# A perceiver layer on one core: attention batches as hardware loops, loops without a prefetch hint, and a later hand-over between head groups

## The chip, the cores and the metric

The kernel runs on one NeuronCore of a Trainium2 chip. The core has five engines with a queue of instructions each: PE (TensorE, matrix multiplication; its weight loads are shown as PEld), DVE (VectorE), ACT (ScalarE), POOL (GpSimd) and SP (SyncE, which here only issues DMAs). The metric is the time of the whole kernel on the device in microseconds; lower is better. The kernel before takes 1385.38 us, the median of 3 runs (1383.72 to 1386.64).

## The reference

Eight sequences of 64 tokens with width 512 attend to a context of 1601 rows with 16 heads of 32, then pass a self-attention without softmax and a mixture of 8 experts (2 per token). Cut to what is computed:

```python
# 1: cross attention (B=8, S=64, LK=1601, H=16, HD=32)
n = layernorm(x)
q = heads(n @ q_w.T + q_b); k = heads(ctx @ k_w.T + k_b); v = heads(ctx @ v_w.T + v_b)
s = where(mask > 0, -inf, q @ k.T / sqrt(32))
x = x + unheads(softmax(s) @ v)
# 2: attention without softmax
n = layernorm(x); x = x + ((n @ W_q.T) @ n.T) @ n
# 3: experts (E=8, D=512, F=2048, top 2 by softmax of the two best logits)
n = layernorm(x)
for e in range(8):
    x = x + cw[:, e:e+1] * (relu(n @ w1[e] + b1[e]) @ w2[e] + b2[e])
```

Inputs and outputs are fp32.

## The kernel before

Every matrix product is three fp32r products: each operand is split into a high part (rounded by ACT or POOL) and a low part (the difference, by DVE or POOL), and hi*hi, hi*lo and lo*hi are added up in PSUM. Such a triple is what `products` issues (line 714 of the profile).

**The attention stage** takes the eight batches one after the other. `steps_of` writes out by hand the order of one batch's work, and PE, ACT and DVE each walk through the same list (`body`), which in the kernel before is unrolled for all eight batches. A batch has two halves (`h`), each for two groups of four heads. The kinds of step are: `s`, scores of one head pair for a quarter of the context (line 752), drained by DVE with mask and row maximum (1126); `e`, exponentials on ACT (554); `v`, two context tiles of values (714), drained by ACT and DVE; `k`, one piece of keys for the next half or the next batch (714, twelve matmuls with 402 columns), drained by ACT (500) and DVE (1087); `t`, the first two transposes of probabilities (804); `w`, the rest of a group's transposes and its weighted values (817). There are eight `k` pieces in a half, numbered 0 to 7. The first `w` of a half stands in front of the pieces 6 and 7, the second behind them.

All groups share one PSUM bank for the weighted values, `pv`. At the end of a `w` step ACT copies part of it (`fold`, 567 and 568), DVE adds that to the rest into `summed` (`group_out`, 1150) and then adds the two low and high halves into `qT` with four small instructions (1157). PE may overwrite `pv` in the next `w` when the semaphore `pv_free` says so (`weigh`, line 813). Before the change `pv_free` rises with the second instruction of 1150, and `att_rows` with the last of 1157.

**Waits.** Waits stand in each engine's own queue. `own` waits and, where the value waited for is in a register (inside a hardware loop), puts a no-operation behind the wait. In a loop the values of all waits are computed by register instructions.

**The end.** Behind the last expert each engine reads a flag and branches over the code for crowded experts (`overflow`, line 323), which these inputs don't need.

Of the kernel before, what the change touches and what calls it, by code (L numbers as in the profile page):

```python
# [23 lines left out]
B, S, D = 8, 64, 512  # L24
# [12 lines left out]
E, F = 8, 2048  # L37
# [17 lines left out]
def steps_of(last):  # L55
    steps = []
    for h in range(2):
        v = [("v", h, j) for j in range((KT + 1) // 2)]
        k = [] if h and last else [("k", 1 - h, j) for j in range(2 * NKC)]
        s = [[("s", 4 * h + 2 * i + rt, j) for j in (2 * u, 2 * u + 1) for rt in range(2)]  # L60
             for i in range(2) for u in range(2)]
        e = [("e", 4 * h + r, 0) for r in range(4)]
        t, w = [("t", 2 * h, 0)], [("w", 2 * h, 0), ("w", 2 * h + 1, 0)]
        steps += s[0] + v[0:2] + s[1] + e[0:1] + v[2:3] + e[1:2] + v[3:4] + s[2] + v[4:6] + s[3] + e[2:3] + v[6:] + e[3:]
        if k:
            steps += k[:5] + t + k[5:6] + w[:1] + k[6:] + w[1:]
        else:
            steps += t + w
    return steps
# [91 lines left out]
def layer(nc, x, ctxT, mask, qwT, kwT, vwT, wqT, bias3, v_b, gate_w, gate_b, w1, b1, w2, b2, out):  # L161
    with ExitStack() as top:
        def sem(name):
            return top.enter_context(nc.semaphore(name))
# [113 lines left out]
        raw_nmx = sem("raw_row_maximum")  # L278
        nmx_done = sem("row_maximum_ready")
        exp_done = sem("row_exponentials_ready")  # L280
        folded_done, att_rows = sem("low_rows_moved"), sem("attention_rows_ready")
        pt_full, pt_hi, pt_lo = sem("probabilities_transposed"), sem("probabilities_hi"), sem("probabilities_lo")
        pt_used = sem("probabilities_used")
        pv_free = sem("weighted_values_drained")
# [25 lines left out]
        LASTB, LASTE = B - 1, E - 1  # L310
# [3 lines left out]
        def own(eng, sem, value):  # L314

            eng.wait_ge(sem, value)
            if not isinstance(value, int):
                eng.nop(nofuse=True)
# [11 lines left out]
        def _(sp):  # L330
            def load_chunk(b, k, first=False):
                if not first:
                    own(sp, c_lo, NKC * b + k - 1)
                src = ctxT[b:b + 1] if isinstance(b, int) else ctxT[bass.ds(b, 1)]
                sp.dma_start(raw[:, k % 2], src[:, :, k * CC:(k + 1) * CC].rearrange(
                    "o (c p) n -> p (o c) n", p=P)).then_inc(ld_raw[k % 2], 16)

            def load_mask(b):
                src = mask[b:b + 1, :] if isinstance(b, int) else mask[bass.ds(b, 1), :]
                sp.dma_start(pr[:, 0, 0:LK].bitcast(I32), src.broadcast_to([P, LK])).then_inc(ld_mask, 16)  # L340
# [16 lines left out]
                             ).then_inc(ld_vw, 16)  # L357
            load_mask(0)

            for b in range(LASTB):  # L360
                for k in range(NKC):
                    load_chunk(b + 1, k)
                own(sp, pt_full, NPT * b + 3 * TPH)
                load_mask(b + 1)
# [35 lines left out]
            def experts(ph):  # L400
                load_w1(ph, 0, 0, ph == 0)
                expert(ph, 0, ph == 0)
                with nc.Fori(1, LASTE, engines=(mybir.EngineType.SP,), hint_back_edge=True) as e:
                    expert(ph, e)
                expert(ph, LASTE, last=True)

            experts(0)
            overflow(sp, experts)
            sp.wait_ge(result_done, 1)
# [5 lines left out]
        def _(pool):  # L415
# [17 lines left out]
            pool.wait_ge(c_lo, 1)  # L433
            for k in range(1, NKC):
                ctx_lo(0, k)
            for b in range(1, B):
                for k in range(NKC):
                    ctx_lo(b, k)
            pool.wait_ge(c_lo, NKC * B)
# [34 lines left out]

            def experts(ph):
                expert(ph, 0, ph == 0)
                with nc.Fori(1, E, engines=(mybir.EngineType.Pool,), hint_back_edge=True) as e:
                    expert(ph, e)

            experts(0)  # L480
# [4 lines left out]
        def _(act):  # L485
# [98 lines left out]
                    if kind == "w":  # L584
                        fold(b, a)

            for b in range(LASTB):
                body(b)
            body(LASTB, True)
            act.wait_ge(pt_hi, NPT * B)  # L590
# [99 lines left out]
            def experts(ph):  # L690
                if ph:
                    w1_part(ph, 0, 0)
                gathered(E * ph)
                expert(ph, 0, ph == 0, first=True)
                with nc.Fori(1, LASTE, engines=(mybir.EngineType.Activation,), hint_back_edge=True) as e:
                    expert(ph, e)
                expert(ph, LASTE, last=True)
                outputs(E * ph + LASTE)
# [8 lines left out]
        def _(pe):  # L707
# [129 lines left out]
                    elif step[0] in "vsk":  # L837
                        item(b, last, step)

            for b in range(LASTB):  # L840
                body(b)
            body(LASTB, True)
            pe.sem_inc(att_over, 1)
# [164 lines left out]
            def experts(ph):  # L1008
                gather(E * ph)
                hidden(E * ph, 0, ph == 0)  # L1010
                if ph == 0:
                    turn_rows()
                expert(E * ph, first=True)
                with nc.Fori(1, LASTE, engines=(mybir.EngineType.PE,), hint_back_edge=True) as e:
                    expert(e + E * ph)
                expert(E * ph + LASTE, last=True)
                scatter(E * ph + LASTE)
# [7 lines left out]
        def _(dve):  # L1025
            steps = [0]
# [118 lines left out]
            def group_out(b, last, g):  # L1145

                own(dve, folded_done, 4 * b + g + 1)
                for rt in range(2):
                    rows = slice(2 * HD * rt, 2 * HD * (rt + 1))
                    ins = dve.tensor_tensor(summed[rows], pv[rows, rt * 2 * P:(rt + 1) * 2 * P], folded[rows], ALU.add)  # L1150
                ins.then_inc(pv_free, 1)
                dve.wait_ge(pv_free, 4 * b + g + 2)
                for a in range(HPC):
                    rows, cols = slice(HD * a, HD * (a + 1)), slice(S * (a % 2), S * (a % 2 + 1))
                    low = slice(P + S * (a % 2), P + S * (a % 2 + 1))
                    tok = slice(b * S, (b + 1) * S) if isinstance(b, int) else bass.ds(b * S, S)
                    ins = dve.tensor_tensor(qT[rows, g, tok], summed[rows, cols], summed[rows, low], ALU.add)
                ins.then_inc(att_rows, 1)

            def body(b, last=False):  # L1160
                for step in STEPS[last]:
# [25 lines left out]
            dve.sem_inc(pt_lo, PTD)  # L1187
            dve.sem_inc(pv_free, 1)
            dve.wait_ge(mask_done, 1)
            for b in range(LASTB):  # L1190
                body(b)
                dve.wait_ge(mask_done, b + 2)
            body(LASTB, True)
            dve.wait_ge(att_rows, 4 * B)
            dve.wait_ge(exp_done, 8 * B)
            for a in range(2):
                for odd in range(2):
# [162 lines left out]
            def experts(ph):  # L1360
                if ph:
                    w1_part(E * ph, 0)
                    picks(E * ph)
                    gathered(E * ph)
                expert(ph, 0, ph == 0, first=True)
                with nc.Fori(1, LASTE, engines=(mybir.EngineType.DVE,), hint_back_edge=True) as e:
                    expert(ph, e)
                expert(ph, LASTE, last=True)
                outputs(E * ph + LASTE)
                add_outputs(E * ph + LASTE, LASTE)  # L1370
                dve.wait_ge(y_out, TT * (E * (ph + 1) + 1))
# [62 lines left out]
```

## Time and profile before

| | |
|---|---|
| median of 3 runs | 1385.38 us (1383.72 to 1386.64) |
| profiled execution, its own time | 1383.72 us |
| its span | 1382.0 us |
| PE, PEld busy | 96%, 90% |
| DVE, ACT, POOL busy | 62%, 47%, 18% |
| mean granted TensorE clock | 0.981 |
| instruction fetch, PE's queue (q8) | 63 packets, 1.03 MB |
| instruction fetch, the other queue (q14) | 34 packets, 0.28 MB |

The span is the time between the first and the last recorded instruction; the profiled execution's own time is 1.72 us longer, and 1.66 us below the median. The attention stage lies between 54 and 919 us, the middle stage between 919 and 988 us, and the experts behind. Batches begin at 53.8 us and every 109.4 us from there. Durations of matmuls overlap: the time a row of matmuls takes is read from start to start.

### The profile page before, as it was taken

The numbers are of one execution on the slowest core, as the hardware profiler recorded it, in microseconds if no ns is written. First come the engines' busy times: TensorE is split into PE (matmuls) and PEld (weight loads), VectorE is DVE, ScalarE is ACT, GpSimd is POOL, SyncE is SP. The second block draws the span as 40 slices with busy tenths as digits, with TensorE's granted clock in tenths as the row PEclk, the third lists the DMA queues.
The fourth block names the chain that finished last, engine by engine and source line by source line (L and its number), as shares of the span: only waits on it lengthen the run. The fifth ranks groups of instructions, "written<-read, shape, count | busy, mean of one in ns | idle before, by whom it ended". The sixth has DMA issues, their size and how long they took to land.

```text
span 1382.0 us, 23942 instructions
## 1 busy us (share of the span) xinstructions
PE 1328.6 (96%) x9296; PEld 1239.0 (90%) x9296; DVE 854.6 (62%) x2116; ACT 643.4 (47%) x1064; POOL 248.2 (18%) x312
## 2 busy tenths in 40 slices
PE   6999999999999999999999999969899999999996
PEld 5699999999999999999999999957798898889985
DVE  5366656656566566566566665676566767667673
ACT  5345445545544634645544544343344544453451
POOL 3003003101200300400400300010122333333330
PEclk9999999999999999999999999988799999999999
DMA  7001201200200210120120100041164555555340
GB/s 275 19 1 51 74 1 43 82 1 26 99 1 1 78 46 1 51 74 1 50 74 1 51 25 1 1 164 62 63 214 152 182 182 179 182 176 189 126 152 33
DMA packets 57177, 109.97 MB, mean 80 GB/s; under 512 B 2532, under 2 KB 20080, under 8 KB 57080
## 3 DMA queue, kind: packets, MB, share of 16 engines
q1 hardware_dynamic: 57080, 108.66, 23.1%
q8 instruction: 63, 1.03, 0.3%
q14 instruction: 34, 0.28, 0.1%
HBM read 107.60 MB, written 1.05 MB: 79 GB/s over the span
## 4 chain that ended last, share of the span: by engine, by line
PE 93%; DVE 3%; ACT 1%; issue 1%; DMA 0%; POOL 0%; SPq 0%; DVEq 0%; ACTq 0%
PE work L714 32%; PE ptp L714 23%; PE ptp L970 11%; PE pv L817 6%; PE ptp L804 6%; PE work L752 6%; PE work L921 2%; PE work L721 1%; PE ptp L941 1%; PE pv L941 1%; PE ptp L721 1%; DVE pt L1141 1%; ACT pt L487 1%; DMA raw<-in_ctxT 0%; DVE xin L1058 0%
## 5 line engine op out<-in xcount | busy, mean ns | idle before, releaser
L714 PE MATMUL ptp<-vw_hi,cx_hi 128*128 128x256 f32 x832 | 241.7, 291 | 0.0
L430 POOL TENSOR_TENSOR cx_lo<-raw,cx_hi 128x1664 fp32r<-128x1664 f32 x31 | 117.8, 3801 | 677.4 <-ACT cx_hi L487 677.4
L714 PE MATMUL ptp<-vw_lo,cx_hi 128*128 128x256 f32 x832 | 235.1, 283 | 0.0
L714 PE MATMUL ptp<-vw_hi,cx_lo 128*128 128x256 f32 x832 | 235.0, 282 | 0.0
L714 PE MATMUL work<-cx_hi,kw_hi 128*128 128x402 f32 x512 | 179.4, 350 | 8.8 <-DVE cx_lo L1078 8.1
L714 PE MATMUL work<-cx_lo,kw_hi 128*128 128x402 f32 x512 | 178.5, 349 | 0.0
L714 PE MATMUL work<-cx_hi,kw_lo 128*128 128x402 f32 x512 | 177.7, 347 | 0.0
L714 PEld LDWEIGHTS ptp<-vw_hi,cx_hi 128*128 128x128 f32 x832 | 158.9, 191 | 16.8 <-issue 16.8
L1141 DVE TENSOR_TENSOR pt<-ptp,pt 128x512 fp32r<-128x512 f32 (+1 forms) x224 | 141.3, 649 | 34.7 <-ACT pt L487 31.2
L714 PEld LDWEIGHTS ptp<-vw_lo,cx_hi 128*128 128x128 f32 x832 | 159.1, 191 | 0.0
L714 PEld LDWEIGHTS ptp<-vw_hi,cx_lo 128*128 128x128 f32 x832 | 159.1, 191 | 0.0
L817 PE MATMUL pv<-pt,vv 128*128 128x256 f32 x832 | 151.0, 303 | 5.1 <-DVE pt L1141 3.3
L1087 DVE SCALAR_TENSOR_TENSOR kk_lo<-work,biasT,kk_hi 128x402 fp32r<-128x402 f32 x128 | 79.3, 634 | 119.5 <-ACT kk_hi L500 119.0
L487 ACT ACTIVATE pt<-ptp 128x512 fp32r<-128x512 f32 (+1 forms) x224 | 125.0, 566 | 49.5 <-PE ptp L804 46.3
L714 PE MATMUL work<-xg_hi,w_hi 128*128 128x192 f32 x512 | 140.5, 274 | 1.3 <-DVE xg_lo L1293 1.3
L472 POOL CAST h<-hf 128x128 fp32r<-128x128 f32 x128 | 91.8, 718 | 271.6 <-ACT hf L683 271.6
L714 PE MATMUL work<-xg_hi,w_lo 128*128 128x192 f32 x512 | 140.3, 274 | 0.0
L714 PE MATMUL work<-xg_lo,w_hi 128*128 128x192 f32 x512 | 140.2, 274 | 0.0
L554 ACT ACTIVATE pr<-pr,nmx 128x1608 f32<-128x1608 f32 x64 | 104.8, 1638 | 74.4 <-DVE nmx L1134 74.4
L500 ACT ACTIVATE kk_hi<-work,biasT 128x402 fp32r<-128x402 f32 x128 | 74.6, 596 | 133.9 <-PE work L714 133.2
L1126 DVE CUSTOM_DVE_ANT_0 pr<-work,negmask 128x402 f32<-128x402 f32 x256 | 134.0, 570 | 1.5 <-PE work L752 1.0
L1120 DVE TENSOR_TENSOR vv<-ptp,vv 128x256 fp32r<-128x256 f32 (+1 forms) x112 | 45.4, 405 | 144.0 <-ACT vv L487 143.5
(188 smaller groups left out, 2745.7 us busy)
## 6 DMA issues: line engine op xcount, KB each, us to landing
w1raw<-in_w SPq DMA_DIRECT2D x32, 1024.0 KB, 5.1
w2raw<-in_w SPq DMA_DIRECT2D x32, 1024.0 KB, 5.9
raw<-in_ctxT SPq DMA_DIRECT2D x32, 832.0 KB, 5.4
pr<-in_mask SPq DMA_DIRECT2D x8, 800.5 KB, 4.4
kwraw<-in_kwT SPq DMA_DIRECT2D x2, 512.0 KB, 4.7
xin<-in_x SPq DMA_DIRECT2D x1, 1024.0 KB, 9.2
qwraw<-in_qwT SPq DMA_DIRECT2D x1, 1024.0 KB, 7.9
pr<-in_vwT SPq DMA_DIRECT2D x2, 512.0 KB, 8.2
```

The lines of the kernel that those rows point to most:

```text
L430: pool.tensor_tensor(cx[1][:, :, sl], raw[:, k % 2], cx[0][:, :, sl].bitcast(F32), ALU.subtract).then_inc(c_lo, 1)
L472: pool.tensor_copy(hs[:, p % 2, f, LANES[0]], hf[:, f, 0:P])
L487: act.activation(dst, src, ACT.Copy).then_inc(signal, 1)
L554: act.activation(row, row, ACT.Exp, bias=nmx[:, r:r + 1], accum_out=total).then_inc(exp_done, 1)
L714: last = pe.matmul(dst, lhs(i, c), rhs(j, c), start=(c == 0 and (i, j) == (0, 0)), stop=(c == n - 1 and (i, j) == (1, 0)))
L752: ins = pe.matmul(work[bank_of(last, both[rt])][:, 0:KC], qbd[i][rows, cc, :], kk[j][rows, cc, k * KC:(k + 1) * KC], start=(i, j) == (0, 0 ...
L804: ins = pe.transpose(ptp[j % PTD][:, (2 * n + rt) * P:(2 * n + rt + 1) * P], pr[:, (2 * g + rt) % 4, (first + n) * P:(first + n + 1) * P], ...
L817: last = pe.matmul(pv[:, rt * 2 * P:(rt + 1) * 2 * P], vv[:, kt, g % 2, rt].rearrange("p a d -> p (a d)"), pt[:, j % PTD, n, rt].rearrange ...
L970: last = pe.matmul(yb[st][:], hs[:, s, f, i * P:(i + 1) * P], w2s[k][:, s, f], start=(p == 0 and f == 0 and (i, k) in ((0, 0), (2, 0))), s ...
L1087: dve.scalar_tensor_tensor(out=kk[1][:, m, sl], in0=work[bank][:, 0:KC], scalar=biasT[:, col:col + 1], in1=kk[0][:, m, sl].bitcast(F32), o ...
L1126: dve.tensor_tensor_reduce(pr[:, a % 4, sl], bank[:, 0:KC], negmask[:, sl], SCALE, LOWEST, ALU.add, ALU.max, smx[:, a, k:k + 1]).then_inc( ...
L1141: dve.tensor_tensor(pt[:, j % PTD, 0:n, :, 1, :], ptp[j % PTD][:, 0:n * 2 * P].rearrange("p (n r d) -> p n r d", n=n, r=2), pt[:, j % PTD, ...
```

## The change

Three things are changed. The seven first batches of the attention stage become one hardware loop on each of the five engines (the eighth stays written out), and all loops, those over experts too, are opened with the engine's own `Fori`, which has no prefetch hint. In `steps_of` the first transposes and the first `w` of a half stand one `k` piece later. And `pv_free` is raised by the last instruction of line 1157, where before it was the second of line 1150; a new semaphore, `summed_done`, takes its place between 1150 and 1157, and `att_rows` is gone.

```diff
@@ steps_of
         if k:
-            steps += k[:5] + t + k[5:6] + w[:1] + k[6:] + w[1:]
+            steps += k[:6] + t + k[6:7] + w[:1] + k[7:] + w[1:]
@@ SP, ACT, PE (and POOL, over 1 to 7, for ctx_lo)
-            for b in range(LASTB):
+            with pe.Fori(0, LASTB) as b:
                 body(b)
             body(LASTB, True)
@@ all five engines
-                with nc.Fori(1, LASTE, engines=(mybir.EngineType.PE,), hint_back_edge=True) as e:
+                with pe.Fori(1, LASTE) as e:
                     expert(e + E * ph)
@@ DVE, group_out
                     ins = dve.tensor_tensor(summed[rows], pv[rows, rt * 2 * P:(rt + 1) * 2 * P], folded[rows], ALU.add)
-                ins.then_inc(pv_free, 1)
-                dve.wait_ge(pv_free, 4 * b + g + 2)
+                ins.then_inc(summed_done, 1)
+                own(dve, summed_done, 4 * b + g + 1)
                 for a in range(HPC):
...
                     ins = dve.tensor_tensor(qT[rows, g, tok], summed[rows, cols], summed[rows, low], ALU.add)
-                ins.then_inc(att_rows, 1)
+                ins.then_inc(pv_free, 1)
@@ DVE
-            for b in range(LASTB):
+            with dve.Fori(0, LASTB) as b:
                 body(b)
                 dve.wait_ge(mask_done, b + 2)
             body(LASTB, True)
-            dve.wait_ge(att_rows, 4 * B)
+            dve.wait_ge(pv_free, 4 * B + 1)
```

DVE's queue shows the second and third part together. This is the latter part of a half, from the last `k` pieces (L1087) over the two `w` steps (L1141, one for each pair of context tiles) to the sums, before:

```order
L1087 SCALAR_TENSOR_TENSOR kk_lo<-work,biasT,kk_hi 128x402 x5
L1141 TENSOR_TENSOR pt<-ptp,pt 128x4x128 x2
L1087 SCALAR_TENSOR_TENSOR kk_lo<-work,biasT,kk_hi 128x402
L1141 TENSOR_TENSOR pt<-ptp,pt 128x4x128 x4
L1141 TENSOR_TENSOR pt<-ptp,pt 128x2x128
L1141 TENSOR_TENSOR pt<-ptp,pt 128x4x128 x2
L1150 TENSOR_TENSOR summed<-pv,folded 64x256 x2
L1157 TENSOR_TENSOR qT<-summed 32x64 x4
L1087 SCALAR_TENSOR_TENSOR kk_lo<-work,biasT,kk_hi 128x402 x2
L1141 TENSOR_TENSOR pt<-ptp,pt 128x4x128 x4
```

And this is DVE's queue of the changed kernel from the end of the first `w` step, inside the loop, where register instructions (REGISTER_ALU, ISA) compute what is waited for and where tokens lie:

```order
L1141 TENSOR_TENSOR pt<-ptp,pt 128x4x128
L316 ISA
L1150 TENSOR_TENSOR summed<-pv,folded 64x256 x2
L1157 ISA
L1157 TENSOR_TENSOR qT<-summed 32x64
L1157 ISA
L1157 TENSOR_TENSOR qT<-summed 32x64
L1157 ISA
L1157 TENSOR_TENSOR qT<-summed 32x64
L1157 ISA
L1157 TENSOR_TENSOR qT<-summed 32x64
L1113 REGISTER_ALU
```

After the sums one `k` piece is drained where before it were two, since piece 6 has moved ahead of the sums.

PE's queue ends a batch with the last weighted values and goes on with the next batch's scores. In the changed kernel the loop's branch stands between them:

```order
L811 REGISTER_ALU
L817 MATMUL pv<-pt,vv 128x256 x4
L811 REGISTER_ALU
L817 MATMUL pv<-pt,vv 128x256 x2
L840 REGISTER_ALU
L840 COMPARE_AND_BRANCH
```

The loop's body on PE has 901 instructions of the program, 808 of them matmuls, which the machine runs as a weight load and a multiplication each: 1,709 in all. The loop over experts has 353 with 321 matmuls, 674 in all (675 before, with the hint). On DVE the attention loop has 370 instructions, 98 of them register instructions, on ACT 199, one of them a load of the function table that now comes in every pass. Its head on PE before, and now:

```order
L1014 UNCONDITIONAL_BRANCH
L1014 BRANCH_PREFETCH_HINT
L1014 ISA
L952 ISA
L714 MATMUL work<-xg_hi,w_hi 128x192
```

```order
L1014 UNCONDITIONAL_BRANCH
L1014 ISA
L952 ISA
L714 MATMUL work<-xg_hi,w_hi 128x192
```

Only the hint is gone from the expert loop.

## Rows read from the trace of the kernel before

**Rows 1.** Page, span and busy time of each engine.
```profile
span 1382.0 us, 23942 instructions
PE 1328.6 (96%) x9296; PEld 1239.0 (90%) x9296; DVE 854.6 (62%) x2116; ACT 643.4 (47%) x1064; POOL 248.2 (18%) x312
```

**Rows 2.** Busy time by stretch: one batch, one pass over an expert; columns in the first line.
```profile
core 0: us, PE busy (x) PEld busy (x) DVE busy (x) ACT busy (x) POOL busy (x), PEclk, DMA share, GB/s
491.60:601.00 109.40, 109.06 (x810) 105.00 (x810) 67.28 (x193) 54.75 (x100) 15.21 (x4) 1.00 0.12 40
1083.90:1131.75 47.85, 47.85 (x323) 43.13 (x322) 33.19 (x55) 22.35 (x29) 15.56 (x32) 1.00 0.52 175
```

**Rows 3.** Waits of PE from 60 to 830 us: us in total, times, longest.
```profile
PE pv L817 <- DVE pt L1141: 2.4, 14, 0.2
```

**Rows 4.** PE, timeline around the first hand-over of pv in a half.
```profile
481.14 0.49 PE L817 MATMUL pv<-pt,vv 128*128 128x256 f32 x2
481.46 0.35 PE L714 MATMUL work<-cx_hi,kw_hi 128*128 128x402 f32 x1
...
485.87 0.60 PE L804 MATMUL ptp<-ident,pr 128*128 128x128 f32 x4
486.23 0.60 PE L817 MATMUL pv<-pt,vv 128*128 128x256 f32 x3
```

**Rows 5.** ACT and DVE, timelines of the same hand-over.
```profile
481.42 0.60 ACT L487 ACTIVATE pt<-ptp 128x512 fp32r<-128x512 f32 x1 [0.32 <-PE ptp L804]
482.04 0.38 ACT L567 ACTIVATE folded<-pv 64x256 f32<-64x256 f32 x1
...
482.84 0.86 DVE L1150 TENSOR_TENSOR summed<-pv,folded 64x256 f32<-64x256 f32 x2
483.74 0.91 DVE L1157 TENSOR_TENSOR qT<-summed 32x64 f32<-32x64 f32 x4
```

**Rows 6.** PE and DVE, timelines of the last half's hand-over, without a k piece.
```profile
912.32 0.86 DVE L1150 TENSOR_TENSOR summed<-pv,folded 64x256 f32<-64x256 f32 x2
...
913.32 0.35 PE L817 MATMUL pv<-pt,vv 128*128 128x256 f32 x1 [1.78 <-DVE summed L1150]
```

**Rows 7.** Line 1014, PE's loop over experts: ns min/median/max, first and last start.
```profile
L1014 PEldq BRANCH_PREFETCH_HINT  x6: 31/31/55, 1036.0 to 1275.6; - x6
L1014 PEldq FUSED_REGOPS  x6: 50/50/50, 1036.2 to 1275.7; - x6
...
L1014 PEldq COMPARE_BRANCH  x6: 88/228/267, 1083.9 to 1323.2; - x6
```

**Rows 8.** DMA queues by window: 491.6 to 601, then 1084 to 1323 us.
```profile
q8 instruction: 7, 0.11, 0.4%
...
q1 hardware_dynamic: 21087, 41.89, 51.4%
q14 instruction: 1, 0.01, 0.0%
```

**Rows 9.** Line 323, the branch over the overflow code, on PE and DVE.
```profile
L323 PEldq COMPARE_BRANCH  x1: 3584/3584/3584, 1372.1 to 1372.1; - x1
...
L323 DVEq COMPARE_BRANCH  x1: 82/82/82, 1374.3 to 1374.3; - x1
```

**Rows 10.** SP, timeline at the end; the store that DVE releases behind its branch.
```profile
1377.23 0.40 SPq L410 DMA_DIRECT2D out<-xs  x1
```

**Rows 11.** Busy time by stretch around PE's longest wait before the last transposes.
```profile
899.20:902.30 3.10, 0.05 (x1) 0.00 (x0) 1.69 (x10) 2.60 (x5) 0.00 (x0) 1.00 0.00 0
902.30:905.80 3.50, 3.42 (x16) 3.34 (x17) 1.38 (x2) 2.85 (x5) 0.00 (x0) 0.51 0.48 170
```

**Rows 12.** Busy time from the start to the first batch, and to the next fetch.
```profile
0.00:53.70 53.70, 37.49 (x145) 28.74 (x145) 25.78 (x40) 22.49 (x27) 13.01 (x13) 0.97 0.53 189
53.70:59.60 5.90, 5.82 (x50) 5.56 (x51) 2.78 (x11) 0.66 (x2) 0.00 (x0) 1.00 0.01 1
```

**Rows 13.** DMA queues from 60 to 61.5 us.
```profile
q8 instruction: 1, 0.02, 4.4%
```

**Rows 14.** DVE and ACT, timelines at the start of a batch.
```profile
494.26 1.00 DVE L1064 TENSOR_SCALAR negmask<-pr 128x1601 bf16<-128x1601 int32 x1
495.29 0.58 DVE L1126 CUSTOM_DVE_ANT_0 pr<-work,negmask 128x402 f32<-128x402 f32 x1
...
495.98 0.38 ACT L514 ACTIVATE vv<-ptp 128x256 fp32r<-128x256 f32 x1 [3.58 <-PE ptp L714]
```

More of the change, by code:

```diff
@@ L280, in layer @@
         exp_done = sem("row_exponentials_ready")
-        folded_done, att_rows = sem("low_rows_moved"), sem("attention_rows_ready")
+        folded_done, summed_done = sem("low_rows_moved"), sem("value_rows_summed")
         pt_full, pt_hi, pt_lo = sem("probabilities_transposed"), sem("probabilities_hi"), sem("probabilities_lo")
@@ L358, in _ @@
             load_mask(0)
-            for b in range(LASTB):
+            with sp.Fori(0, LASTB) as b:
                 for k in range(NKC):
@@ L402, in experts @@
                 expert(ph, 0, ph == 0)
-                with nc.Fori(1, LASTE, engines=(mybir.EngineType.SP,), hint_back_edge=True) as e:
+                with sp.Fori(1, LASTE) as e:
                     expert(ph, e)
@@ L435, in _ @@
                 ctx_lo(0, k)
-            for b in range(1, B):
+            with pool.Fori(1, B) as b:
                 for k in range(NKC):
@@ L476, in experts @@
                 expert(ph, 0, ph == 0)
-                with nc.Fori(1, E, engines=(mybir.EngineType.Pool,), hint_back_edge=True) as e:
+                with pool.Fori(1, E) as e:
                     expert(ph, e)
@@ L585, in body @@
                         fold(b, a)
-            for b in range(LASTB):
+            with act.Fori(0, LASTB) as b:
                 body(b)
@@ L694, in experts @@
                 expert(ph, 0, ph == 0, first=True)
-                with nc.Fori(1, LASTE, engines=(mybir.EngineType.Activation,), hint_back_edge=True) as e:
+                with act.Fori(1, LASTE) as e:
                     expert(ph, e)
@@ L838, in body @@
                         item(b, last, step)
-            for b in range(LASTB):
+            with pe.Fori(0, LASTB) as b:
                 body(b)
@@ L1189, in _ @@
             dve.wait_ge(mask_done, 1)
-            for b in range(LASTB):
+            with dve.Fori(0, LASTB) as b:
                 body(b)
@@ L1365, in experts @@
                 expert(ph, 0, ph == 0, first=True)
-                with nc.Fori(1, LASTE, engines=(mybir.EngineType.DVE,), hint_back_edge=True) as e:
+                with dve.Fori(1, LASTE) as e:
                     expert(ph, e)
```

## The prediction, made before the changed kernel ran

> **What bounds the kernel now.** I read the page first: PE is busy for 1328.6 of 1382.0 us, and the next engine, DVE, for 854.6 [rows 1]. Then the busy time by stretch, since the change lies in two stages: in a batch of the attention PE is busy for 109.06 of 109.40 us, in a pass over an expert for all of it, both at the full clock, 2.4 GHz, with DVE at 67.28 and 33.19 us [rows 2]. Then the waits: from 60 to 830 us, seven batches, PE waited 2.4 us in 14 pieces of at most 0.2 us, all at the last values of a second `w` step [rows 3]. So PE sets the end, and it has no slack: whatever makes it wait is paid in full, and nothing that speeds up another engine is worth more than those 2.4 us. The question for each part of the change is whether it opens a hole in PE's stream.
>
> **Part 1, `pv_free` later and one `k` piece less in front of the second `w`.** After the first `w` step of a half, PE does pieces 6 and 7 from 481.46 to 485.87, 2.205 us each, then a transpose step, and 0.36 us later it starts on `pv` at 486.23 [rows 4]. Meanwhile ACT folds from 482.04, DVE's 1150 runs from 482.84 to 483.70 and 1157 from 483.74 to 484.65 [rows 5]. Before, `pv` is free at 483.70, 2.5 us ahead of need. In the changed order only piece 7 lies between, so PE is ready at 481.46 + 2.205 + 0.36 = 484.03. With the old release that would still be in time. With the new one it is 484.65, and from the release to PE's start it takes 0.14 us: where no piece lies between, 1150 ends at 913.18 and PE starts at 913.32 [rows 6]. So PE starts at 484.79, a hole of 0.76 us. The register instructions and the no-operation that now stand around 1157 can lengthen that; a register instruction's record is 0.05 us [rows 7], three of them behind the wait make 0.15. I take 0.80 and keep 0.6 to 1.1. It happens in both halves of the seven batches and in the first of the eighth: 15 times, 12.0 us. In the last half 1157 lengthens an open wait of 1.78 us [rows 6] by its own 0.91 and a little: 1.0 us. **Sum 13.0 us** (10 to 18). What is queued behind PE's wait on `pv` is the rest of the group and all that follows.
>
> The transposes moved behind piece 5 gain nothing: no wait of PE on them is in the list [rows 3], only the 0.2 us pieces at the end of the second `w`, which depend on the last transpose there and stay. ACT and DVE see the same sequence around the first `w` as before (one piece between `t` and `w`). SP's mask load waits for transposes of the second half and so goes 2.2 us later, with the loads of context queued behind it; they are wanted in the latter half of the next batch.
>
> **Part 2, the attention loop on PE.** Register instructions: 81 are added to 808 matmuls. PE's queue runs ahead of the array, and in a pass over an expert that has such instructions PE is busy for all 47.85 us [rows 2]; I cost them at nothing, the cover being those queued matmuls. The branch is another matter. The trace has two prices for it. In the expert loop a taken branch is a record of 0.23 us and leaves no gap, as PE has no idle time in the pass [rows 2, 7]; nothing was fetched for PE in five passes (no q8 packet in 239 us), so the 675 instructions stayed on board [rows 8]. Where the target is not on board, at the branch over the overflow code, the branch holds PE's queue for 3.58 us [rows 9]. DVE's branch there starts at 1374.3, and what it releases starts at 1377.23, 2.9 us later [rows 9, 10].
>
> Which one applies to a body of 1,709 instructions? Code comes in packets of 16 KB, 7 in a batch of about 1,630 instructions [rows 2, 8], so about 256 in one. Before the first batch PE ran 290 recorded weight loads and multiplications and some ten waits; some 100 later, at 59.6, it had reached a block's end, if the packet that falls between 60 and 61.5 us started, as at the end of the trace, about 1 us behind that point [rows 12, 13]. So the loop's head lies about 150 instructions inside a block, and the body covers the last 106 of it, six whole blocks and a bit more of an eighth; behind that the ninth is fetched ahead, as code always is. The largest loop shown to stay has 675 instructions in three or four blocks. Nine blocks are far beyond that. I take the fetch, with 0 as the lower bound and 3.6 as the upper one for the hole alone.
>
> The Trainium skill, Advanced Engine Details and Errata, section ISA Cache, gives TensorE 128 KB in lines of 16 KB, which is 2,048 instructions or eight lines. By the plain count the body would fit and the branch be free, by lines with one fetched ahead it would need nine and miss its head in every pass. No row here shows which.
>
> The price of a miss: 3.6 us less the roughly 0.4 us of matmuls that PE still has queued when it branches is 3.2 us. That length has a second cost. PE's wait of 3.1 us at 899 was followed by 3.4 us at the lower clock, 1.2 GHz (granted 0.51 over the stretch) [rows 11]; PE has full work behind the branch, so half of the 3.4 is lost, 1.7 us. Together 4.9 us, six taken back edges: **29.7 us** (19 without the clock's share, 33 with a fetch delayed by other DMA).
>
> **Part 3, the other engines' loops.** ACT's loop reloads its function table in each pass; at the batch's start it idles for 3.58 us [rows 14], which hides that. DVE ends the mask at 495.26 [rows 14] and has 370 instructions in its body. Should it also miss, it starts on the scores 2.9 us later; PE needs their banks only after two value steps, so this costs at most 1 us a pass, and nothing if PE stands still too. DVE, at 67 of 109 us, has room for its register instructions, up to 0.1 us for each of 98. The expert loops lose a hint for code that was on board: nothing.
>
> **The sum.** 1383.72 (the profiled execution's own time) + 13.0 + 29.7 = 1426.4 us. That execution was 1.66 us below the median, so against the median I expect 1428.
>
> **Rivals.**
>
> *The attention loop stays on board.* Then a back edge is free like the expert loop's and only part 1 is left: 1385.4 + 13.0 = 1398 (1395 to 1404). For it: fetches stop altogether in the expert loop, so PE holds at least four blocks and perhaps many more. Against it: nothing in the trace holds more than four. 24%.
>
> *A branch without a hint pays wherever it goes.* Then the expert loop's five back edges cost 4.9 us each as well: 1428 + 24.5 = 1453. For it: every unhinted far branch in the trace pays 2.9 or 3.6 us, and every cheap one has its hint. Against it: the cheap ones fetched nothing [rows 8], which a hint for absent code would have to. 8%. The Trainium skill, Runtime: NRT & Kernel Launch, section Instruction fetch mechanics, has a branch stall when its target is outside the current two pages. The expert loop spans more than two pages and no packet came in its passes, so the trace doesn't bear this out in so narrow a form.
>
> *Not slower.* One mechanism: the loop is on board, and with transposes one piece later ACT and DVE enter each `w` ahead, so that `fold` starts earlier than 0.42 us after PE's last value and the new release still comes before PE is ready; it needs 0.76 us at 15 places, and decides if `pv` is free by 484.03. The 2.4 us of small waits could then go: 1383. Against it: ACT's fold is held by the transposed tile that ends at 482.02 [rows 5], one that the new order leaves in place. 5%.
>
> **How the numbers follow.** 60% for the forecast (its own range 1416 to 1436), 24% for the loop on board, 8% for all branches, 5% for not slower, and 3% for mixtures such as DVE's misses alone, near 1405. The range 1393 to 1441 takes in the first two cases and leaves out about 2 in 10. No change means within 0.2%, 2.8 us, about what a measurement of this kernel can tell. Not slower splits into faster 3% and same 4%, so slower is 93%.
>
> **What would show it.** In the changed kernel's waits PE should wait on DVE's qT sums (line 1157) 16 times, for 0.7 to 1.0 us. Six idle stretches of 3 us or more should stand between the last values of a batch and the first scores of the next, each with a q8 packet in it and followed by a stretch at the lower clock, and a looped batch should take 109.4 + 1.6 + 4.9 = 116 us. If batches take 111 us and q8 is silent, the loop is on board and the forecast wrong by 30 us; if expert passes grow beyond 47.9 us, the hint mattered. If `t` now waits, or SP's loads come late, a step that I costed at nothing was wrong.

## The result, and the profile of the changed kernel

| | before | changed |
|---|---|---|
| median of the runs | 1384.55 us (1380.93 to 1386.64) | 1432.89 us (1431.87 to 1433.19) |
| profiled execution's span | 1382.0 us | 1428.4 us |
| mean granted TensorE clock | 0.981 | 0.972 |
| code packets for PE (q8), for DVE and others (q14) | 63, 34 | 79, 51 |
| one batch inside the loop | 109.40 us | 116.14 us |
| one expert pass | 47.85 us | 47.85 us |

The ratio is 1.0351 (95% interval 1.0331 to 1.037), or 48.3 us more. The forecast was 1428 us: its two terms of 13.0 and 29.7 us on top of the median it started from, 1385.38. From here on the runs of the kernel before that were taken beside the changed one count, 1384.55 us.

The page answers [rows 1]. PE still sets the end, with 15 us more busy time for the same 9,296 matmuls and 31 us more in which it isn't busy at all; DVE and POOL did the same work as before:

```profile
span 1428.4 us, 26441 instructions
PE 1343.9 (94%) x9296; PEld 1250.1 (88%) x9296; DVE 854.5 (60%) x2116; ACT 649.4 (45%) x1070; POOL 248.1 (17%) x312
...
q8 instruction: 79, 1.29, 0.4%
q14 instruction: 51, 0.41, 0.1%
...
PE 89%; DVE 4%; issue 3%; ACT 2%; POOL 1%; DMA 0%; DVEq 0%; SPq 0%; ACTq 0%; POOLq 0%
```

The last line is the chain of the work that ended last. "issue" in it, 3% of 1428 us, is time in which no other engine is late: the instructions themselves are. PE's waits of the whole span say how often (us in total, times, longest):

```profile
PE work L752 <- issue: 20.5, 6, 3.6
PE pv L817 <- DVE qT L1157: 13.2, 16, 2.9
...
PE pv L817 <- DVE pt L1141: 2.8, 16, 0.2
```

Both of the first two are new: in the attention stage [rows 3] has the third and no other. Six times PE stands still ahead of line 752, the first scores of a batch, once for each taken back edge. Sixteen times it waits for the sums of line 1157.

**The hand-over of `pv`.** These are PE's and DVE's timelines of a first hand-over inside the loop; they answer [rows 4] and [rows 5]:

```profile
390.63 0.35 PE L714 MATMUL work<-cx_lo,kw_hi 128*128 128x402 f32 x1
...
391.00 0.60 PE L804 MATMUL ptp<-ident,pr 128*128 128x128 f32 x4
392.25 0.72 PE L817 MATMUL pv<-pt,vv 128*128 128x256 f32 x4 [0.65 <-DVE qT L1157]
```

```profile
390.23 0.86 DVE L1150 TENSOR_TENSOR summed<-pv,folded 64x256 f32<-64x256 f32 x2 [0.17 <-ACT folded L568]
391.19 0.91 DVE L1157 TENSOR_TENSOR qT<-summed 32x64 f32 x4
```

Line 1157 ends at 392.10 and PE starts at 392.25, 0.15 us later. Line 1150 had ended at 391.09, before PE was done with its transposes at 391.60. So here the release at 1150 would have been in time and the one at 1157 is not.

**The back edge.** PE's timeline from the last values of one batch to the first scores of the next, and the durations of the branch records at the loops' ends (ns: shortest, median, longest), for PE's and DVE's attention loop and PE's expert loop:

```profile
396.65 0.98 PE L817 MATMUL pv<-pt,vv 128*128 128x256 f32 x6 [0.17 <-DVE pt L1141]
401.09 0.45 PE L752 MATMUL work<-kk_hi,qbd_hi 64*128 64x402 f32 x2 [3.46 <-issue]
```

```profile
L840 PEldq COMPARE_BRANCH  x7: 83/3734/3828, 162.9 to 862.1; - x7
...
L1190 DVEq COMPARE_BRANCH  x7: 60/68/72, 167.5 to 866.6; - x7
...
L1014 PEldq COMPARE_BRANCH  x6: 76/210/232, 1129.7 to 1369.0; - x6
```

The branch of line 840 holds PE's queue for 3.73 us, the one of line 1014, just as unhinted, for 0.21. Of its seven executions six are taken. The wider view is the busy time by stretch around that hole. The second stretch is the hole itself, the last one a whole pass:

```profile
core 0: us, PE busy (x) PEld busy (x) DVE busy (x) ACT busy (x) POOL busy (x), PEclk, DMA share, GB/s
393.00:397.30 4.30, 4.13 (x35) 3.88 (x34) 2.77 (x5) 2.18 (x4) 0.00 (x0) 1.00 0.69 257
397.30:401.05 3.75, 0.33 (x3) 0.12 (x2) 2.24 (x7) 2.04 (x3) 0.00 (x0) 1.00 0.02 4
401.05:402.00 0.95, 0.91 (x10) 0.92 (x12) 0.47 (x1) 0.00 (x0) 0.00 (x0) 1.00 0.00 0
402.00:405.40 3.40, 3.40 (x19) 2.92 (x16) 0.49 (x1) 0.00 (x0) 0.00 (x0) 0.50 0.03 10
405.40:410.00 4.60, 4.60 (x39) 4.47 (x40) 2.34 (x10) 0.75 (x3) 0.00 (x0) 1.00 0.03 5
401.09:517.23 116.14, 111.16 (x808) 106.39 (x809) 67.64 (x194) 55.79 (x101) 15.19 (x4) 0.99 0.12 38
```

PE does almost nothing for 3.75 us, works for 0.95 us at the full clock, then for 3.40 us at 0.50, which is 1.2 GHz: 19 matmuls there, 39 in the 4.60 us behind. The whole pass takes 116.14 us.

The code traffic of the hole (397 to 401.1 us), then of the pass (401.09 to 517.23), in packets, MB and share:

```profile
q8 instruction: 1, 0.02, 2.1%
```

```profile
q8 instruction: 9, 0.15, 0.6%
```

One packet falls in the hole and nine in a pass, where a batch had seven [rows 8]. Eight of the nine are the blocks that the body lies in, its head's among them. The ninth is the block past its end.

**The account.** The two traces were set side by side from score start to score start of each half batch. The difference of the spans is 46.4 us:

| place | worked out from | us |
|---|---|---|
| six holes at the back edge | halves of 59.27, 59.21, 59.18, 58.95, 58.90, 59.21 us less 55.75 each, what a looped half takes without a stall | 20.2 |
| lower clock behind them | halves of 58.48, 57.20, 57.19, 57.19, 57.22, 57.21 us less 55.75 | 10.0 |
| hand-overs and register instructions | 14 looped halves, 55.75 less 54.73 before, and 0.75 for the eighth batch's first | 15.0 |
| last half | 51.78 us against 49.07 from its first scores to the first transposes of line 849 | 2.7 |
| start, middle stage, experts | -1.8, -0.4, +0.6 | -1.6 |

### The profile page after: what moved, and what is told of

It reads as the page before. It is cut to its first block, busy times and chain, and to the rows that moved or that the text cites. A ratio compares the mean times of both kernels' runs of the same rounds, so it can differ in the third digit from the quotient of the medians.

```text
span 1428.4 us, 26441 instructions
## 1 busy us (share of the span) xinstructions
PE 1343.9 (94%) x9296; PEld 1250.1 (88%) x9296; DVE 854.5 (60%) x2116; ACT 649.4 (45%) x1070; POOL 248.1 (17%) x312
## 4 chain that ended last, share of the span: by engine, by line
PE 89%; DVE 4%; issue 3%; ACT 2%; POOL 1%; DMA 0%; DVEq 0%; SPq 0%; ACTq 0%; POOLq 0%
PE work L714 29%; PE ptp L714 22%; PE ptp L970 10%; PE pv L817 6%; PE work L752 6%; PE ptp L804 6%; PE work L921 2%; PE work L721 1%; PE ptp L941 1%; PE pv L941 1%; DVE summed L1150 1%; PE ptp L721 1%; DVE qT L1157 1%; DVE pt L1141 1%; ACT pt L487 1%
## 5 line engine op out<-in xcount | busy, mean ns | idle before, releaser
L714 PE MATMUL ptp<-vw_hi,cx_hi 128*128 128x256 f32 x832 | 245.6, 295 | 0.0
L714 PE MATMUL ptp<-vw_lo,cx_hi 128*128 128x256 f32 x832 | 238.6, 287 | 0.0
L714 PE MATMUL ptp<-vw_hi,cx_lo 128*128 128x256 f32 x832 | 238.1, 286 | 0.0
L714 PEld LDWEIGHTS ptp<-vw_hi,cx_hi 128*128 128x128 f32 x832 | 162.8, 196 | 17.9 <-issue 17.9
L1141 DVE TENSOR_TENSOR pt<-ptp,pt 128x512 fp32r<-128x512 f32 (+1 forms) x224 | 141.5, 649 | 46.8 <-ACT pt L487 45.0
L817 PE MATMUL pv<-pt,vv 128*128 128x256 f32 x832 | 152.6, 306 | 16.0 <-DVE qT L1157 13.2
L714 PEld LDWEIGHTS ptp<-vw_lo,cx_hi 128*128 128x128 f32 x832 | 162.8, 196 | 0.0
L714 PEld LDWEIGHTS ptp<-vw_hi,cx_lo 128*128 128x128 f32 x832 | 162.7, 196 | 0.0
L1087 DVE SCALAR_TENSOR_TENSOR kk_lo<-work,biasT,kk_hi 128x402 fp32r<-128x402 f32 x128 | 78.9, 634 | 115.4 <-ACT kk_hi L500 114.9
L817 PEld LDWEIGHTS pv<-pt,vv 128*128 128x128 f32 x832 | 113.3, 192 | 24.2 <-issue 16.5
```

The lines of the kernel that those rows point to most:

```text
L714: last = pe.matmul(dst, lhs(i, c), rhs(j, c), start=(c == 0 and (i, j) == (0, 0)), stop=(c == n - 1 and (i, j) == (1, 0)))
L817: last = pe.matmul(pv[:, rt * 2 * P:(rt + 1) * 2 * P], vv[:, kt, g % 2, rt].rearrange("p a d -> p (a d)"), pt[:, j % PTD, n, rt].rearrange ...
L1087: dve.scalar_tensor_tensor(out=kk[1][:, m, sl], in0=work[bank][:, 0:KC], scalar=biasT[:, col:col + 1], in1=kk[0][:, m, sl].bitcast(F32), o ...
L1141: dve.tensor_tensor(pt[:, j % PTD, 0:n, :, 1, :], ptp[j % PTD][:, 0:n * 2 * P].rearrange("p (n r d) -> p n r d", n=n, r=2), pt[:, j % PTD, ...
```

## The experiments

The theory after the result: the back edges cost about 30 us because the head of PE's body has left the chip when the branch comes, and it has left since the body lies over one block too many; the hand-overs cost 13 to 15 us; DVE's loop and the expert loops' lost hints cost nothing by themselves. All ratios are to runs of the kernel before on the same chip, with 95% intervals. What is given per half is read from first score to first score.

### pe_head: PE's loop begins at a block's start

The loop construct can place the head at a given slot of a 256-instruction block. Nothing else changes from the changed kernel.

```diff
-            with pe.Fori(0, LASTB) as b:
+            with nc.Fori(0, LASTB, engines=(mybir.EngineType.PE,),
+                         head_slot={mybir.EngineType.PE: 0}) as b:
```

> The changed kernel, with PE's attention loop loaded so that its first instruction stands at the start of a 16 KB block of code. Its 1,709 instructions then lie in seven blocks where they lay in eight. Theory (PE keeps eight blocks, the body's and the one fetched ahead; in the changed kernel the ninth pushed out the loop's head): the six holes of 3.4 to 3.8 us at the back edges go, PE's fetches stop after the first pass, and the stretches at the lower clock behind the holes go with them: 29 to 33 us less, near 1402. DVE's miss of 3.0 us stays and, no longer hidden by PE's, may cost up to 1 us a pass. Rival (PE keeps fewer than eight blocks, the place of the head is nothing): holes, fetches and time stay, 1431 to 1435.

Measured: 1410.23 us (1409.64 to 1411.16), ratio 1.0181 [1.0158, 1.0203]. The branch, and the DMA queues from 200 to 800 us:

```profile
L840 PEldq COMPARE_BRANCH  x8: 76/208/315, 41.2 to 843.4; - x8
```

```profile
q1 hardware_dynamic: 11280, 21.14, 10.7%
q14 instruction: 26, 0.21, 0.1%
```

There is no q8 packet in 600 us: from the second pass on, PE fetches nothing. The same 1,709 instructions stay on board when they begin at a block's start. The stall is gone, and with it 22.7 us of the 48, less than the 29 to 33 that the theory had. What took the rest back is in PE's waits from 52 to 975 us, where the second line is new:

```profile
PE pv L817 <- DVE qT L1157: 13.9, 16, 3.6
PE work L752 <- DVE smx L1126: 7.2, 12, 1.2
```

DVE still misses its own head (q14 above), idles up to 3.4 us at 1126, and PE now waits for the score banks: 7.2 us over six passes. The halves in which this happens take 57.3 us in the middle, 1.6 more than their neighbours. In the changed kernel PE stood still at the same time, so the same delay cost nothing.

### att_hints: a prefetch hint for the attention loops

On the changed kernel, SP, ACT, PE and DVE alike:

```diff
-            with pe.Fori(0, LASTB) as b:
+            with nc.Fori(0, LASTB, engines=(mybir.EngineType.PE,), hint_back_edge=True) as b:
```

> The changed kernel, with the prefetch hint for the back edge of the attention loop on SP, ACT, PE and DVE (one more instruction at the head of each pass, nothing else). Theory (the cost of the back edge is a fetch that starts only when the branch is taken): with the hint the fetch is under way before, PE's and DVE's stalls shrink from 3.6 and 3.0 us to below 1 us and the clock stays up, 25 to 33 us less, 1400 to 1408. Rival (the hint is armed 100 us ahead of the branch and its block is pushed out again, or it does nothing): 1431 to 1435, with the same holes.

Measured: 1402.53 us (1401.94 to 1406.33), ratio 1.0131 [1.0105, 1.0158]. Branch, DMA queues from 200 to 800 us, and PE's first wait:

```profile
L840 PEldq COMPARE_BRANCH  x7: 80/221/267, 166.4 to 835.7; - x7
```

```profile
q1 hardware_dynamic: 11808, 21.99, 11.3%
```

```profile
PE pv L817 <- DVE qT L1157: 14.1, 16, 3.8
```

Neither q8 nor q14 has a packet in those 600 us. So the hint doesn't merely start the fetch of the head earlier, as the theory had it: there is no fetch. The first pass shows what differs. These are PE's code packets in it, of the changed kernel (57 to 162.5 us) and of this one (60 to 166 us):

```profile
q8 instruction: 7, 0.11, 0.5%
```

```profile
q8 instruction: 6, 0.10, 0.4%
```

Counted from the first scores, and less the 1.4 us that a stretch at the lower clock costs at the start of this pass, four of the first six come within 0.3 us of their places in the changed kernel and two within 2.1 us. So the head lies at about the same place in its block. The seventh, at 161.67 us and 1.2 us ahead of the changed kernel's branch, is that of the block behind the body, and with the hint it doesn't come, here or in loops_mended below. Then eight blocks are enough and the head stays. How the hint holds that packet back isn't shown. What is left, 1.3%, is the hand-over and the register instructions.

### free_early: `pv_free` back at line 1150

On the changed kernel, so that the loops without hints and the new order stay:

```diff
-                ins.then_inc(summed_done, 1)
-                own(dve, summed_done, 4 * b + g + 1)
+                ins.then_inc(pv_free, 1)
+                own(dve, pv_free, 4 * b + g + 2)
...
-                ins.then_inc(pv_free, 1)
+                ins.then_inc(summed_done, 1)
```

> The changed kernel, with pv_free raised by the second instruction of line 1150 again; order of steps and loops stay as changed. Theory (PE waits at the first hand-over of each half for the four instructions of 1157): PE's 13.2 us of waits on 1157 fall to about 1.8 us, the one of the last half on 1150, so 10 to 12 us less, 1421 to 1423. Rival (ACT and DVE are late anyway, and the wait only changes its name): less than 4 us.

Measured: 1423.82 us (1421.01 to 1428.71), ratio 1.0271 [1.0244, 1.0299]: 9.1 us below the changed kernel. PE's waits from 52 to 975 us:

```profile
PE work L752 <- issue: 20.8, 6, 4.0
PE pv L817 <- DVE pt L1141: 4.6, 17, 0.7
```

The waits on 1157 are gone and the six stalls are the same, so the two costs are separate. The gain is smaller than the waits that went: 13.2 us, of which 1.8 stay as the last half's wait on 1150. In its profiled execution the lower clock lasted 6.8 us behind each back edge, where in the changed kernel it was 3.4 in five of six. The halves behind those edges take 57.5 us on average, and the last looped half, which has no lower clock, takes 55.0. That is 2.5 us each, about 1 us more than in the changed kernel. The four runs part in the same way: the two with a mean granted clock of 0.966 took 1428.7 and 1425.9 us, the two with 0.970 took 1421.0 and 1421.7.

### expert_no_hint: only the expert loops lose their hint

On the kernel before, `hint_back_edge=True` is taken from its five expert loops.

> The kernel before, without the hint in the expert loops, and nothing else changed. Theory (675 instructions stay on board, so the hint is worth nothing): the same time as before within 0.2%, passes of 47.85 us, no PE fetch from the second pass on. Rival (an unhinted back edge pays wherever it goes): five holes of 3.6 us on PE with a stretch at the lower clock behind each, 20 to 25 us more.

Measured: 1383.74 us (1382.15 to 1388.66), ratio 0.9994 [0.998, 1.0008]. PE's 63 code packets are unchanged too. The hint is worth nothing for a body of 675 instructions that stays on board. This ends the rival of a branch that pays wherever it goes.

### order_only, late_only, order_and_late: the hand-over taken apart

All on the kernel before, with its unrolled batches. First the order alone, second the release alone, third both:

```diff
-            steps += k[:5] + t + k[5:6] + w[:1] + k[6:] + w[1:]
+            steps += k[:6] + t + k[6:7] + w[:1] + k[7:] + w[1:]
```

```diff
-                ins.then_inc(pv_free, 1)
-                dve.wait_ge(pv_free, 4 * b + g + 2)
+                ins.then_inc(att_rows, 1)
+                own(dve, att_rows, 4 * b + g + 1)
...
-                ins.then_inc(att_rows, 1)
+                ins.then_inc(pv_free, 1)
```

> The kernel before with only the order of steps changed (first transposes and first w one k piece later; pv_free as before, all unrolled). Theory (pv is free at about 2.1 us after the end of w, PE is back after one piece at 2.4 us): still in time, so the same as before within 0.2%, at most 0.1 us of waiting at each of 15 hand-overs. Rival (one piece is not enough cover even for the early release): 5 us more.

> The kernel before with only the release of pv moved behind 1157 (order as before, all unrolled). Theory (two pieces cover 4.4 us, the release comes 3.1 us after the end of w): 1.0 us more, all of it in the last half where no piece stands between. Rival (each hand-over pays the 0.95 us of 1157 whatever lies between): 15 us more.

> The kernel before with both, unrolled. Theory (neither costs anything alone, together the cover is 0.7 us too short): 15 waits of 0.6 to 0.8 us and 1 us in the last half, 10 to 13 us more than before, 1395 to 1399, and no fetch stall. Rival (the 12 to 14 us of waits seen in the looped kernels come from register instructions on DVE): under 6 us.

Measured: order_only 1387.01 us, ratio 1.002 [1.0006, 1.0035]; late_only 1386.55 us, 1.0021 [1.0007, 1.0035]; order_and_late 1397.12 us, 1.0098 [1.0068, 1.0129]. The waits of PE from 52 to 975 us, one fence a kernel, in the same order:

```profile
PE pv L817 <- DVE pt L1141: 3.9, 16, 0.3
...
PE pv L817 <- DVE summed L1150: 1.8, 1, 1.8
```

```profile
PE pv L817 <- DVE qT L1157: 3.7, 1, 3.7
...
PE pv L817 <- DVE pt L1141: 2.9, 16, 0.2
```

```profile
PE pv L817 <- DVE qT L1157: 12.6, 16, 4.8
...
PE pv L817 <- DVE pt L1141: 3.4, 16, 0.8
```

The second's half batches are those of before; its one wait is 1.9 us longer than the 1.78 of [rows 6]. Each edit alone costs about 0.2%, both together 1.0%. Without the order, the late release is late once, in the last half, which with the clock behind that wait takes 2.7 us more. Without the late release, the order never has PE wait for the sums except there. A half takes 54.73 us before and with late_only, 54.87 with order_only, 55.48 with both: 0.75 us over before at 15 places. So most of the loss needs both.

### pe_dve_head: both heads at a block's start

pe_head's edit, and the same on DVE's loop.

> The changed kernel with PE's and DVE's attention loops both loaded at the start of a block. With PE's alone it took 1410.2, DVE's branch still stalled DVE for 2.8 to 3.1 us and PE waited 7.2 us on DVE's score drains. DVE's body has 370 instructions, its packets are 8 KB, 128 instructions. Theory (DVE keeps four such blocks; from a block's start the body takes three, and the fourth is the one fetched ahead): DVE's stall goes too, and the time falls to that with hints, 1401 to 1404. Rival (DVE keeps fewer, or its place makes no difference): 1409 to 1411 with the stalls as they are.

Measured: 1399.81 us (1397.33 to 1401.74), ratio 1.0109 [1.0078, 1.014]. DMA queues from 200 to 800 us and the wait at the top:

```profile
q1 hardware_dynamic: 11808, 21.99, 11.2%
```

```profile
PE pv L817 <- DVE qT L1157: 13.7, 16, 3.3
```

Again no code packet at all, and pe_head's wait on 1126 is gone: DVE's miss is worth 0.7% where nothing hides it. DVE's body of 370 instructions stays when it starts a block of 128 (its packets have 8 KB). A half takes 55.68 us here on average and 55.77 in att_hints, 0.2 and 0.3 more than with order_and_late. These kernels share order and release; they differ in the loops, that is in the register instructions and ACT's table load. Over 14 halves this is 3 to 4 us.

### pe_head_64 and pe_head_100: where the limit lies

pe_head with 64 and 100 in place of 0.

> The changed kernel with PE's attention loop loaded 64 instructions behind the start of a block. Body and offset are 1,773 instructions, 19 short of seven blocks. Theory (eight blocks kept, one of them the one fetched ahead): no PE fetch between the first and the last pass and no hole at the back edges, about 1410 like the loop at a block's start. Rival (it was not the number of blocks but the exact start of a block that mattered): six holes of 3.4 to 3.8 us, about 1432.

> The changed kernel with PE's attention loop loaded 100 instructions behind the start of a block. Body and offset are 1,809 instructions, 17 into an eighth block. Theory (eight blocks kept, one of them the one fetched ahead): the ninth is fetched when PE enters the eighth, the head goes, and there are six holes, about 1432, although only 36 instructions separate it from the loop at 64. The fetch ahead starts 17 instructions before the branch, so the hole may be longer than 3.8 us, its fetch waiting behind the other. Rival (the block is dropped only when the fetched one has arrived, or more than eight are kept): about 1410 without holes.

Each ran once, so there is no interval: 1411.09 and 1436.53 us. PE's branch with 64:

```profile
L840 PEldq COMPARE_BRANCH  x8: 76/208/315, 43.2 to 843.6; - x8
```

and with 100, with the code packets from 200 to 800 us and PE's stalls:

```profile
L840 PEldq COMPARE_BRANCH  x8: 83/3779/4737, 43.3 to 867.2; - x8
```

```profile
q8 instruction: 45, 0.74, 0.5%
```

```profile
PE work L752 <- issue: 22.1, 6, 4.6
```

An offset that differs by 36 instructions decides over 25 us. 64 + 1709 = 1773 ends within seven blocks of 256 (1,792), 100 + 1709 = 1809 in the eighth. The 45 packets are nine in each of five passes: the eight blocks of the body and one past its end. So PE keeps eight blocks, the one fetched ahead among them, and a ninth pushes out the head.

The Trainium skill, Advanced Engine Details and Errata, section ISA Cache, gives TensorE 128 KB in lines of 16 KB, 256 instructions each. That is eight lines, and these runs agree. The Trainium skill, Advanced Engine Details and Errata, section ISA Cache, also says that there are only two lines. The Trainium skill, Runtime: NRT & Kernel Launch, section Instruction fetch mechanics, has a window of two pages for a branch. These runs differ from both, and the runs decide.

### loops_mended: loops with hints, old order, early release

att_hints and free_early together, with the old order of steps: the changed kernel's loops and nothing else of it.

> The changed kernel with its loops over batches, but with prefetch hints on them, pv_free released early and the old order of steps: only the loops and their register instructions are left of the change. Theory (the parts are fetch, lower clock behind it, and the release; register instructions cost about 3 us): 1385 to 1389, within 0.4% of before. Rival (something else in the loops costs): over 1392.

Measured: 1386.89 us (1383.69 to 1389.18), ratio 1.001 [0.9999, 1.0021]. The looped form costs 0 to 3 us where its head is hinted, and its register instructions cost only about 0.1 us a half (about 54.87 and 54.73 by turns), less than the 0.2 in pe_dve_head. So what pe_dve_head pays beyond that is probably DVE's or ACT's instructions on the way to the hand-over that PE waits for, and not PE's own. That is inferred from the two kernels; no run took them out.

### last_half: the wait before the last transposes

The last half has no pieces of keys to fill it, and PE waits 3.1 us there, before and after. On the kernel before, and in the last half alone, one step of exponentials moves behind the last values:

```diff
-        steps += ... + s[3] + e[2:3] + v[6:] + e[3:]
+        tail = e[2:3] + v[6:] if k else v[6:] + e[2:3]
+        steps += ... + s[3] + tail + e[3:]
```

> The kernel before, with the last values (v 6) of the last half ahead of the exponential e of row block 6 in the order of steps, for ACT alone a change: ACT drains the values 1.7 us earlier and PE, which waits 3.1 us for that drain before the first transposes, goes on 1.0 to 1.3 us earlier; its stretch at the lower clock may go too (1.7 us). 1 to 3 us less than before, 1381 to 1384. Rival (DVE's row maxima stand in the way, or the exponentials, now later, hold the second group up): the same as before.

Measured: 1382.4 us (1380.28 to 1386.07), ratio 0.999 [0.9977, 1.0002]. These are PE's waits in that half (line numbers are one higher here) and the stretch at the lower clock, which answers [rows 11]:

```profile
PE pv L818 <- DVE pt L1142: 1.9, 2, 1.8
...
PE ptp L805 <- issue: 1.8, 1, 1.8
```

```profile
904.30:907.70 3.40, 3.40 (x19) 3.40 (x17) 1.38 (x2) 1.47 (x3) 0.47 (x1) 0.51 0.94 334
```

The wait before the transposes is 1.8 us, 1.3 less than before. But behind the transposes PE now waits 1.8 us for DVE's line 1142. In the kernel before, where that line is 1141, no such wait was over 0.5 us. The stretch at the lower clock comes later and is as long, 3.4 us. The half as a whole gained 0.2 us, 48.90 against 49.07, so the rival is nearer than the theory, and the ratio's interval takes in 1. No version here is shown to beat the kernel before.

## Why the prediction came out, step by step

- **What bounds the kernel** held: PE before, PE after, and every hole in its stream was paid.
- **The miss at the back edge** held, with its reason: pe_head, pe_head_64 and pe_head_100 show that it is the number of blocks. The head lies about 100 instructions inside its block, not the 150 of the forecast: counted from the first scores, PE's last packet before the branch comes after 109.7 us in the changed kernel, and in pe_head_100 after 109.7 too once its 1.45 us at the lower clock are taken off. The limit for 1,709 instructions lies between 64 and 100, so both figures are beyond it, the true one narrowly. The hole was 20.2 / 6 = 3.4 us (3.2 forecast), the lower clock 1.45 us in five of six and 2.7 in the first (1.7 forecast), together 30.2 us against 29.7. The forecast's terms of 3.2 and 1.7 us give 29.4 for six edges, so its own sum is 0.3 us off.
- **The hand-over** was 0.75 us at 15 places, 11.2 us (0.80 and 12.0 forecast), and order_and_late shows it apart from the loops. The forecast's step that the order alone is in time is right for the waits on the sums, which order_only has once. But it took the order for free, and order_only costs 0.14 us a half and 0.2% in all.
- **The term that was sized wrongly most: register instructions.** PE's were costed at nothing behind queued matmuls, and DVE's at the 0.04 us by which 0.76 was rounded up. The looped halves took 0.2 to 0.3 us more than unrolled ones with the same order and release, 3 to 4 us in all. With the hand-over's own 0.75 that is 1.0 us a half, still within the 0.6 to 1.1 that was kept, but not the 0.80 taken. loops_mended, where PE doesn't wait for the sums inside the loop, pays about 0.1; that points to instructions on the path that PE waits for, which is not shown by a run of its own.
- **The last half** cost 2.7 us where 1.0 was forecast. The wait grew by 1.1 us, as it should [rows 6], and for the rest the trace shows more time at the lower clock: 6.8 us around the end of the same 3.1 us wait, not 3.4, and another 3.4 us behind the wait for the sums. The rows for it are at the end. Why it stays low longer is open, as it is for the first back edge.
- **DVE's miss**: the forecast had it uncertain, at up to 1 us a pass, and nothing if PE stands still too. It did miss in each pass, as its waits from 60 to 970 us show, and PE stood still too:

```profile
DVE pr L1126 <- issue: 19.6, 6, 3.4
```

  pe_head shows what it is worth otherwise, and the bound of 1 us a pass was too low: the waits are 7.2 us, 1.2 a pass, the halves grow by 1.6, and by the medians, pe_head less pe_dve_head, it is 10.4 us.
- **The expert hints** were worth nothing (expert_no_hint), **SP's mask load** and **the moved transposes** have no line among PE's waits.

Of the spans' 46.4 us the forecast had 42.7. It was short by 3.0 for hand-overs with their register instructions, 1.7 for the last half and 0.5 for the back edges, and stages that the change doesn't touch gave back 1.6. The medians differ by 1.9 us more than the spans, since the changed kernel's profiled execution was further below its median (its own time is 1430.12) than the one before.

## What to carry to other kernels

A loop on an engine pays at its back edge if body, offset of its head and the block fetched ahead don't fit in what that engine keeps, so look for code packets inside a steady pass, that is, one behind the first: none means that it stays, and the branch is then as cheap as any; if there are some, place the head at a block's start or give the hint, and look for the next engine's miss behind the one that you mended. A release that moves later and a buffer that is wanted earlier can each be nearly free and cost 1% together: compare the time from the release to the need, not the number of instructions moved. And where a wait is already open on a path over another engine, that engine's small instructions may no longer be covered.

## What the runs showed of the hardware

- PE's limit is sharp: an offset of 64 instructions leaves no fetch in 600 us, one of 100 leaves 45 packets. With the hint the block behind the body isn't fetched (6 packets in the first pass, not 7), and the body stays from an offset of about 100 too.
- A missed branch held PE's queue for 3.73 us in the middle and for up to 4.74 (pe_head_100). Of DVE's the idle time before 1126 tells: up to 3.4 us. A taken branch whose target was on board was about 0.21 us on PE.
- The lower clock behind a hole of about 3.5 us lasts 3.4 or 6.8 us, in the same kernel at different back edges. In the last half of the changed kernel it was the longer, at the place of [rows 11], and it fell once more behind the wait for the sums:

```profile
944.55:951.35 6.80, 5.41 (x25) 5.33 (x26) 2.73 (x6) 4.77 (x10) 0.00 (x0) 0.51 0.62 184
951.35:954.75 3.40, 3.40 (x30) 3.36 (x29) 2.24 (x4) 1.74 (x4) 1.65 (x2) 0.97 0.98 340
...
958.40:961.80 3.40, 2.80 (x13) 2.83 (x14) 1.22 (x4) 0.60 (x1) 0.00 (x0) 0.50 1.05 391
```

No run here decides which of the two lengths comes.
